# ScalarE's order of copying transposed P and normalising the next head in a fused attention block

**Profile.** One profiled execution on the slowest core, in us unless ns is written; L12 is line 12 of the kernel. 1 busy time (PEld: TensorE's weight loads), 2 busy tenths in 40 slices (PEclk: granted clock), 3 DMA queues, 4 the chain that ended last, 5 costly groups with the idle time before them and its releaser, 6 DMA issues.

```text
span 1732.1 us, 27666 instructions
## 1 busy us (share of the span) xinstructions
PE 1663.3 (96%) x8424; PEld 1389.8 (80%) x8424; DVE 1246.4 (72%) x2230; ACT 797.4 (46%) x2120; POOL 742.0 (43%) x603
## 2 busy tenths in 40 slices
PE   7999999999999999999989987999999999989998
PEld 5777888887888888888878776888888888768887
DVE  7779667668778778778783665666766767677775
ACT  4233222425445445445454366666566656642221
POOL 3445444445455455445453244544455454222221
PEclk9999999999999999999999998999999999999999
DMA  4455565543101101101012332323232332323231
GB/s 140 132 167 182 174 206 174 155 117 109 61 23 63 61 24 61 61 27 58 31 55 78 97 104 91 102 94 108 101 126 101 113 112 81 123 64 104 89 109 49
DMA packets 121897, 169.98 MB, mean 98 GB/s; under 512 B 9440, under 2 KB 62944, under 8 KB 121824
## 3 DMA queue, kind: packets, MB, share of 16 engines
q1 hardware_dynamic: 112480, 164.66, 29.1%
q10 hardware_dynamic: 9344, 4.40, 0.9%
HBM read 124.99 MB, written 44.04 MB: 98 GB/s over the span
## 4 chain that ended last, share of the span: by engine, by line
PE 80%; DVE 8%; ACT 4%; issue 4%; POOL 2%; DMA 1%; SPq 0%; DVEq 0%; ACTq 0%; POOLq 0%
PE bank L320 22%; PE bank L322 22%; PE bank L321 22%; PE bank L348 5%; PE bank L2184 4%; PE bank L1928 3%; PE bank L2133 3%; ACT p L1153 1%; DVE w_o L312 1%; ACT p L1160 1%; POOL wop L445 1%; DVE raw L1346 1%; DVE st L354 1%; DMA raw<-l_k_dram 1%; DVE k_raw L1435 1%
## 5 line engine op out<-in xcount | busy, mean ns | idle before, releaser
L445 POOL TENSOR_TENSOR wop<-raw,wop 128x1024 fp32r<-128x1024 f32 x60 | 145.7, 2434 | 193.5 <-ACT wop L900 193.5
L320 PE MATMUL bank<-w_o,o_t 128*128 128x512 f32 x512 | 211.1, 412 | 1.4 <-DVE x L1489 1.4
L322 PE MATMUL bank<-w_o,o_t 128*128 128x512 f32 x512 | 201.2, 393 | 0.0
L321 PE MATMUL bank<-w_o,o_t 128*128 128x512 f32 x512 | 199.8, 390 | 0.0
L1153 ACT ACTIVATE p<-sm,nmx 128x128 f32<-128x128 f32 x256 | 99.7, 391 | 98.1 <-PE bank L348 56.6
L755 POOL TENSOR_TENSOR q_sq<-q_raw 128x512 f32<-128x512 f32 x64 | 71.4, 1116 | 165.7 <-ACT q_raw L913 165.7
L900 ACT ACTIVATE wop<-raw 128x1024 fp32r<-128x1024 f32 x62 | 64.7, 1059 | 146.0 <-PE bank L322 139.2
L981 ACT ACTIVATE p_t<-bank 128x512 fp32r<-128x512 f32 x64 | 38.3, 599 | 201.4 <-PE bank L348 201.4
L830 POOL TENSOR_TENSOR bm<-m,b_sb 128x512 f32<-128x512 f32 x64 | 81.8, 1290 | 100.1 <-DMA b_sb<-bias_dram 68.1
L320 PE MATMUL bank<-wop,cb 128*128 128x512 f32 x280 | 113.3, 405 | 11.5 <-DVE wop L1392 5.6
L320 PE MATMUL bank<-cb,xn_t 128*128 (+1 forms) x288 | 118.8, 412 | 0.0
(11 more groups left out here) (259 smaller groups left out, 4743.9 us busy)
## 6 DMA issues: line engine op xcount, KB each, us to landing
v_d<-stg SPq DMA_DIRECT2D x64, 256.0 KB, 2.5
k_d<-stg SPq DMA_DIRECT2D x64, 256.0 KB, 2.1
raw<-l_q_dram SPq DMA_DIRECT2D x64, 256.0 KB, 3.6
raw<-l_o_dram SPq DMA_DIRECT2D x64, 256.0 KB, 3.5
k_t<-k_d SPq DMA_DIRECT2D x32, 512.0 KB, 4.8
v<-v_d SPq DMA_DIRECT2D x32, 512.0 KB, 3.3
raw<-l_k_dram SPq DMA_DIRECT2D x19, 512.0 KB, 4.5
pk<-f_p_dram SPq DMA_DIRECT2D x33, 256.0 KB, 3.7
```

What stands on the lines that cost most here:

```text
L320: pe.matmul(dst, lh, rh, start=(first and k == 0), stop=False)
L321: pe.matmul(dst, lh, rl, start=False, stop=False)
L322: last = pe.matmul(dst, ll, rh, start=False, stop=(final and k == n - 1))
L445: eng.tensor_tensor(wop[:, g % RING, 1], raw_block(W_OPERAND[g % STEPS]), wop[:, g % RING, 0].bitcast(F32), ALU.subtract).then_inc(op_low, 1)
```

**Starting point.**

| what | value |
|---|---|
| time, median of 3 | 1735.71 us (1734.77 to 1738.04) |
| profiled execution, own time | 1734.2 us |
| its span | 1732.1 us |
| TensorE busy (PE) | 1663.3 us, 96% |
| VectorE busy (DVE) | 1246.4 us, 72% |
| ScalarE busy (ACT) | 797.4 us, 46% |
| GpSimd busy (POOL) | 742.0 us, 43% |
| chain that ended last, on TensorE | 80% |
| stretch 1195 to 1225 us: PE, DVE, ACT, POOL busy | 29.32, 21.14, 18.38, 15.00 us of 30 |

**Computes.**

```python
x = _rmsnorm(hidden_states, ln_weight)
h_q = (x @ w_q.T).reshape(b, lq, H, DH)
h_k = (key_value_states @ w_k.T).reshape(b, lk, H, DH)
h_v = (key_value_states @ w_v.T).reshape(b, lk, H, DH)
score = jnp.einsum('bqhd,bkhd->bhqk', h_q, h_k)
score = score + position_bias[None]
score = jnp.where(m, score, -jnp.inf)
score = jax.nn.softmax(score, axis=-1)
score = jnp.where(m, score, 0.0)
attn = jnp.einsum('bhqk,bkhd->bqhd', score, h_v).reshape(b, lq, H * DH)
out = attn @ w_out.T
return hidden_states + out
```

**Change tried.** In ScalarE's program for a head, the copy of the second half's transposes moves from behind the normalising of the next head's first half to ahead of it. For the very last head, which has no next one, nothing changes.

```diff
                     if more:
                         exps(i + j, 1 - j, 1)
+                    pt1_evac(1)
+                    if more:
                         normalised(i + j, 1 - j, 0)
-                    pt1_evac(1)
                     if not late and j == 0:
                         o_highs()
```

**Effect.** Run time went down by 1.1%.

| | before | after |
|---|---|---|
| time, median of 4 | 1735.24 us (1733.65 to 1738.04) | 1715.23 us (1714.17 to 1720.03) |
| span of the profiled execution | 1732.1 us | 1712.1 us |
| TensorE busy | 1663.3 us | 1654.8 us |
| start of the first product with V | 1045.79 us | 1043.87 us |
| start of the last product with V | 1524.35 us | 1503.02 us |

The ratio is 0.9888, 95% interval 0.9865 to 0.9912: 20 us faster, where 12.7 us were forecast (1735.7 to 1723).

The account below looks back on a forecast made before the run. TensorE was taken to bound the second layer's attention. Fourteen steady waits (9.5 us) plus three longer waits shrinking by 1.17 us each (3.5 us) made 13.0 us, giving 1723 us, range 1718 to 1728.

Parts of the forecast that it names:

- TensorE bounds the stage: Second layer's attention: TensorE is busy for 29.32 of 30 us between 1195 and 1225 us.
- its only steady wait is for this copy in the first head of a turn: TensorE idles 0.68 us once a turn for ScalarE's copy, in the head whose copy is followed by the output weights.
- the later end of the normalising disturbs nobody: Normalising would end near 1210.05 us; its reader, the next transposes, comes at 1214.77 and does not notice.
- the other head does not wait: Of the two heads in each turn, only one shows the 0.68 us wait; the other has none.
- the half microsecond that it gave: In the turn shown, the moved copy would end near 1208.9 us, half a microsecond before TensorE wants it.
- the whole 0.68 us goes: TensorE's idle time before starting on V, 1209.43 to 1210.11 us in the turn shown, vanishes entirely.
- 14 x 0.68 = 9.5 us: Gain from one 0.68 us wait removed per turn: 12 waits seen between 1140 and 1520 us, two more such turns earlier.
- 2 x 1.17 = 2.3 us: First turn's two longer waits each shrink by the normalising's 1.17 us, part of 3.5 us for three waits.
- the kind of hidden wait that the prediction feared in every turn: Rival: TensorE meets another wait each turn, for VectorE's sums or a late load; time stays at 1735; within 0.2%: 0.05.
- a forecast of 1.2: Last turn's one longer wait shrinks by the normalising's 1.17 us, part of 3.5 us for three waits.

**Why the prediction was right in kind and too small in size.**

The main cause of the gain: ScalarE's copy of the second half's transposes (transposed P, which TensorE multiplies by V) now ends before TensorE wants it, so TensorE no longer stops once in each of turns 1 to 14, the steady ones of the stage's 16 turns of two heads. That stop cost 0.98 us a turn (30.53 to 29.55 us), 13.8 us in all. With the new order put into the first heads of those 14 turns alone the kernel took 1719.3 us against 1735.4, and its turns were as short as with the full change.

**The mechanism was named rightly.** The prediction said that TensorE bounds the stage, that its only steady wait is for this copy in the first head of a turn, that the later end of the normalising disturbs nobody, and that the other head does not wait. All four held: TensorE is busy for 30.00 of 30 us in the steady turns after (1195 to 1225 us), shows no new wait in them, and the new order in the second heads changed nothing there (29.55 us a turn with it and without). Only the margin was smaller than the half microsecond that it gave: the copy ends 0.15 us before the weight load that reads it.

**The step that failed is the size of the stop: "the whole 0.68 us goes", 14 x 0.68 = 9.5 us.** The step took the idle time in front of the product with V as the price of the stop. The whole stop went, but it was worth 0.98 us, which is 4.3 us more over 14 turns. Matmuls start every 0.23 us and are listed with 0.39 us each, so the idle time begins to count 0.16 us after the next matmul could have started. And behind a stop the first weights are loaded in the open: their load starts together with the product with V in the kernel before (both 1210.11 us), and 0.23 us ahead of it in the unbroken stream of the changed kernel (1199.35 and 1199.58). From the start of these eight products to the next product took 0.92 us before and 0.80 after, 0.12 more, nearly all of it between the first and the second of the eight (0.21 and 0.11 us in the two traces). 0.68 + 0.16 + 0.12 = 0.96 of the 0.98. The Trainium skill, "Perfetto Trace Analysis", section "Tensor Engine Instruction (MATMUL, LD_WEIGHTS)", says that the end of a matmul in a profile is estimated, not observed. The trace is in keeping with that, with 0.39 us shown where the next one starts after 0.23, but cannot tell an estimated end from a real overlap. That weights are pulled ahead of a running matmul stands in the Trainium skill, "TensorE: Matmul & The Clock Gate", Part 2, "Step-by-step: what each phase is for". The trace agrees, with the 0.23 us by which that load leads in the unbroken stream.

That the difference is a fixed part of a stop was tested by putting the copy behind one or two of the four normalising instructions. Behind two, TensorE stands idle for 0.10 us ahead of the product with V, so short that the row does not list it, and the turn is 29.93 us, 0.38 longer than with the full change: 0.28 over the idle time, as 0.98 is 0.30 over 0.68. Behind one, the product starts on time and the turn is 0.10 us longer, with the weight load alone late. So idle time at the matmul is not the measure.

**The first turn was forecast at 2 x 1.17 = 2.3 us (two waits, each shorter by the length of the normalising) and gave 3.8.** With the new order there alone the kernel took 1731.8 us and the first turn fell from 33.1 to 29.4 us. Its two waits shrank by 1.16 and 0.67 us, less than forecast, and a wait of 0.71 us for VectorE's query sums is new there, the kind of hidden wait that the prediction feared in every turn. The clock made up for it: before, the granted clock was 0.60 of full speed between 1058 and 1062 us and 0.68 between 1070 and 1074, after stops of 3.44 and 2.05 us, and the products with V there took 1.74 and 2.04 us; with the new order it was 1.00 and they took 1.16. By the waits alone the turn would have lost about 1.1 us; the other 2.6 of the 3.75 us are put down to the clock, an estimate by difference from these rows. The prediction had no term for the clock.

**The last turn** gave 1.8 us for a forecast of 1.2; in the three traces with the old order there it took 17.6 to 18.0 us, in the three with the new one 16.2 to 16.9. Its wait, which was to shrink by 1.17 us, went from 2.70 to 0.66 us, and lay between 2.31 and 2.70 us in the traces with the old order and 0.66 and 1.35 us in those with the new; what moves it within them was not tried.

**Rest of the 20 us.** Of the profiled span, 1.9 us came ahead of the stage and 1.3 went back behind it. Neither is the change's: the first product with V came between 1043.6 and 1047.4 us in six traces of kernels that are the same up to there, and two kernels with one order from the second turn on needed 207.8 and 209.6 us from the last product to the end. What makes these stretches vary was not tried.

The range (1718 to 1728) was held too tight about a sum whose main term had been read off one column.

**What to carry to other kernels.**

Price a stop of TensorE from start to start: the gap between the two matmuls around it, less the gap that the same stream shows without a stop, and the same again for the next few behind it. Idle time at the matmul was too low by up to 0.30 us here (0.68 us for a cost of 0.98, 0.10 and unlisted for 0.38); the idle time listed at the weight load was nearer, about 0.13 us too high (1.11 and 0.52). When a short copy feeds the engine that bounds the stage, put it ahead of longer work of its own engine whose reader comes late, and look for stretches in which the granted clock falls behind a stop: there a changed stop can be worth more than its own length.

**What the runs showed of the hardware that was not expected.**

In the first turn of the kernel before the granted clock fell behind a stop of 2.05 us (0.68 between 1070 and 1074 us, after 1.00 between 1062 and 1070), while in the changed kernel it stayed at 1.00 behind stops of 2.28 and 1.39 us, and in the last turn of the kernel before at 1.00 behind one of 2.70 us (1514 to 1518 us): here the length of the one stop ahead of it did not tell what the clock would do. And with the copy behind one of the four normalising instructions TensorE lost 0.10 us a turn although the first product with V started on time: its weight load alone was late, 0.19 us behind the start of the last output product where it otherwise starts with it (1199.59 and 1199.40 us, against 1199.35 for both), and the next product came 0.89 us after the product with V instead of 0.80.
